# Sparse attention on one core: the next batch's rows loaded ahead and its projections placed beside the mix of branches, with PSUM copies and the row normalization on ScalarE

**Profile.** The page is one execution under the profiler, slowest core; times in us unless marked ns, Lnnn a source line. Parts: engine busy times, 40 slices in busy tenths (PEclk is TensorE's granted clock), DMA queues, the critical chain, the costliest instruction groups (busy, mean ns, idle before and its releaser), DMA issues. The chain is left out here.

```text
span 6318.8 us, 143584 instructions
## 1 busy us (share of the span) xinstructions
PE 5043.5 (80%) x47932; PEld 3253.4 (51%) x47932; DVE 4382.2 (69%) x8850; ACT 2715.4 (43%) x4034; POOL 1175.1 (19%) x2987
## 2 busy tenths in 40 slices
PE   4888788788878779769967995897699576786799
PEld 2555555455555545445644664565456434444455
DVE  4887788698788835478758765876687465666455
ACT  2554454455445412135633662464356443453421
POOL 2101110100111100104411440243044211221100
PEclk8888788888878889879978996998799788988999
DMA  3443444244244320010101101010101111111300
GB/s 80 96 95 78 108 97 109 79 95 99 72 117 97 85 57 14 27 41 26 28 24 39 29 22 51 20 27 19 47 25 27 43 61 55 47 49 64 99 14 14
DMA packets 216452, 359.42 MB, mean 57 GB/s; under 512 B 59492, under 2 KB 129140, under 8 KB 214660
## 3 DMA queue, kind: packets, MB, share of 16 engines
q1 hardware_dynamic: 215940, 352.58, 21.0%
HBM read 131.84 MB, written 66.65 MB: 31 GB/s over the span
## 5 line engine op out<-in xcount | busy, mean ns | idle before, releaser
L963 ACT ACTIVATE n_PT<-n_PS 128x1024 f32<-128x1024 f32 (+1 forms) x768 | 776.7, 1015 | 319.8 <-PE n_PS L865 146.6
L1021 DVE TENSOR_REDUCE n_mp<-n_PS 128x1 f32<-128x512 f32 (+3 forms) x1536 | 738.7, 550 | 111.6 <-PE n_PS L817 76.8
L728 POOL TENSOR_SCALAR_AFFINE_SELECT n_PT<-n_PT 128x256 f32<-128x256 f32 (+2 forms) x2048 | 652.5, 346 | 857.3 <-ACT n_PT L963 811.6
L1524 PE MATMUL s_PS<-s_RX,s_RB 64*128 64x192 f32 x4096 | 566.9, 434 | 137.8 <-DVE s_E L1918 71.2
L1524 PEld LDWEIGHTS s_PS<-s_RX,s_RB 64*128 64x128 f32 x4096 | 467.6, 253 | 269.4 <-issue 172.0
L1021 DVE TENSOR_REDUCE a_mp<-a_PS 128x1 f32<-128x512 f32 (+3 forms) x768 | 381.2, 551 | 187.1 <-PE a_PS L817 167.5
L1762 ACT ACTIVATE s_E<-s_PS 128x512 f32<-128x512 f32 x512 | 277.8, 595 | 441.1 <-PE s_PS L1513 440.5
L252 PE MATMUL m_ps<-m_xT,m_W 128*128 128x512 f32 x1024 | 464.5, 596 | 2.5 <-DVE m_Wd L431 2.5
L817 PE MATMUL n_PS<-n_KT,n_QT 112*128 112x512 bf16 (+3 forms) x1536 | 424.7, 339 | 45.2 <-DVE n_mp L1021 17.5
L1918 DVE TENSOR_TENSOR s_E<-s_E,s_PS 128x512 f32<-128x512 f32 x512 | 333.2, 681 | 176.9 <-ACT s_Btok L1773 174.7
L883 PE MATMUL n_PS<-n_PT,n_Vst 128*9 128x128 f32 x12288 | 418.5, 277 | 37.1 <-POOL n_PT L728 27.0
(11 more groups left out here) (482 smaller groups left out, 10263.8 us busy)
## 6 DMA issues: line engine op xcount, KB each, us to landing
s_CS<-s_AK SPq DMA_DIRECT2D x1024, 128.0 KB, 2.4
s_tauB<-s_tau_rows SPq DMA_DIRECT2D x272, 128.0 KB, 2.5
n_QT<-n_mst SPq DMA_DIRECT2D x128, 128.0 KB
n_q_parts<-n_QpT SPq DMA_DIRECT2D x48, 256.0 KB
n_QT<-n_q_parts SPq DMA_DIRECT2D x128, 96.0 KB
s_DR<-s_decays SPq DMA_DIRECT2D x512, 3.0 KB
s_DW<-s_decays SPq DMA_DIRECT2D x512, 3.0 KB
s_xs_rows<-s_Y SPq DMA_DIRECT2D x4, 2048.0 KB, 8.1
```

The costliest lines, as they stand in the source:

```text
L728: return self.pool.affine_select(out=x, in_=x, compare_op=ALU.is_ge, fill=0.0, base=base, pattern=[[0, n] for n in shape[:-1]] + [[sign, s ...
L963: act.activation(self.PT[g % 2][:, u, 0:n], self.ubuf(at)[:, 0:n], ACT.Exp).then_inc(self.s["P_taken"], 1)
L1021: ins = dve.tensor_reduce(self.mp[:, k0 // 4, 0, i:i + 1], bank[:, col:col + kn * P], AX, ALU.max)
L1524: mm = pe.matmul(GB[1 - k % 2][:, hh, c, :], RB[q][r, t:t + P], RX[q][r, 2 * k + c, :], start=True, stop=True)
```

**Starting point.**

- measured, median of 3: 6319.26 us (6318.66 to 6326.13)
- the profiled execution: 6320.65 us, span 6318.8 us
- TensorE busy: 5043.5 us (80%)
- VectorE busy: 4382.2 us (69%)
- ScalarE busy: 2715.4 us (43%)
- GpSimd busy: 1175.1 us (19%)
- stretch 4392 to 4434 us: TensorE, VectorE, ScalarE busy: 15.11, 15.65, 6.89 of 42 us, granted clock 0.62
- stretch 4434 to 4500 us: the same: 40.52, 43.46, 9.95 of 66 us, granted clock 0.69
- stretch 4580 to 4960 us: the same: 354.07, 278.22, 220.68 of 380 us, granted clock 0.98

**Computes.**

```python
qkv = x @ w_qkv                                  # 32 query heads, 8 key/value heads, head size 8
ck = relu(kb @ k_cw1 + k_cb1) @ k_cw2 + k_cb2    # keys compressed in blocks of 16 rows; cv likewise
c_out = softmax(mask(q . ck)) . cv               # branch 1: compressed
sel_idx = top_k(softmax(mean_g(q . ck)), 8)      # which blocks a row may read
rq, rk = rope(q), rope(k)
f_out = softmax(rq . rk over chosen blocks) . v  # branch 2: selected
s_out = softmax(rq . rk over a window of 64) . v # branch 3: window
gates = sigmoid(x @ w_gate + b_gate)
out = (gates[0] * c_out + gates[1] * f_out + gates[2] * s_out) @ w_out
x3 = layernorm(x + out)
```

**Modification.** The heads take a `tail`: TensorE turns the next batch's rows (loaded during the heads into the storage of `QpT`) after its last score work, and ScalarE copies them. The loop is peeled: preparation of batch 0 stands ahead of it, and an iteration runs chunks, heads, and then the end of its batch interleaved with the preparation of the next. ScalarE takes the projections out of PSUM (the gates go to a buffer `graw`, to which VectorE adds the bias in one instruction) and applies the normalization with a scale and a shift for each row. `xin` is loaded a second time for the residual. The last batch has its own copy of the iteration's code.

```diff
-    def pe_heads(self):
+    def pe_heads(self, tail=None):
...
         self.pe_body(False, True)
+        if tail:
+            tail()
         pe.wait_ge(self.s["PV_copied"], self.pc["PV_copied"].next())
...
-        xT = Oc[:, :, :].rearrange("p c d -> p (c d)").rearrange("p (k t) -> p k t", k=KD)
-        OT = QTf
+        xT = QTf
+        OT = pt1[:, 4096:6144].rearrange("p (k t) -> p k t", k=KD)
+        Qp = sb("Qp", [P, 3, KD, T], BF16)
+        QpT = [Qp[:, i] for i in range(3)]
+        xnext = Qp[:, 0:2].rearrange("p a k t -> p (a k t)").bitcast(F32).rearrange("p (c d) -> p c d", d=D)
...
+        def batches(eng, body, *cursors):
+
+            with loop(eng, BATCH - 1, *cursors) as b:
+                body(b, True)
+            for c, _ in cursors:
+                c.base, c.n = c.base + c.n, 0
+            body(BATCH - 1, False)
... SyncE
+                    if more:
+                        sp.dma_start(xnext, x_v[b + 1]).then_inc(s["x_loaded"], 16)
...
+                def body(b, more):
+                    heads(b, more)
+                    if more:
+                        rows_first()
                     sp.wait_ge(s["res"], res.next())
                     sp.sem_inc(apart, 1)
                     sp.dma_start(o_v[b], xin[:, :, :]).then_inc(s["stored"], 16)
+                    if more:
+                        parts()
                     sp.wait_ge(s["stored"], sto.next(16))
                     sp.sem_inc(apart, 1)
+                    if more:
+                        sp.dma_start(xin[:, :, :], x_v[b + 1]).then_inc(s["x_again"], 16)
... TensorE: turn_x uses banks 4 to 6; inputs, outputs, prepare, chunks are the code of before
+                def body(b, more):
+                    chunks()
+                    A.pe_heads(turn_x if more else None)
+                    if more:
+                        inputs()
+                    outputs()
+                    if more:
+                        prepare(True)
+                    else:
+                        pe.wait_ge(s["out_taken"], outt.next(4))
... in prepare
+                    if done:
+                        pe.wait_ge(s["out_taken"], outt.next(4))
+                        pe.sem_inc(apart, 1)
                     pe.wait_ge(s["kv_grouped"], kvl.next())
... ScalarE
+                def inputs():
+                    for c in range(NT):
+                        act.wait_ge(s["tok_ready"], tokr.next())
+                        tok = bank(4 + c % 2)
+                        act.activation(QKV[:, c, 0:QW], tok[:, 0:QW], ACT.Copy, scale=SCALE)
+                        act.copy(QKV[:, c, QW:], tok[:, QW:QW + 2 * DK])
+                        ins = act.copy(graw[:, c, :], tok[:, QW + 2 * DK:WN])
...
+                    if done:
+                        act.wait_ge(s["LN_ready"], lnr.next())
+                        for c in range(NT):
+                            ins = act.activation(xin[:, c, :], xin[:, c, :], ACT.Identity, bias=shift[:, c, :], scale=rl[:, c, :])
+                        ins.then_inc(s["res"], 1)
... VectorE
+                def normal():
                     dve.wait_ge(s["std"], std.next())
                     dve.reciprocal(rl[:, :, :], rl[:, :, :]).then_inc(A.s["own_dve"], 1)
                     dve.wait_ge(A.s["own_dve"], own.next())
-                    dve.tensor_tensor(xin[:, :, :], xin[:, :, :], mv[:, :, 0:1].broadcast_to([P, NT, D]),
-                                      ALU.subtract).then_inc(A.s["own_dve"], 1)
+                    dve.scalar_tensor_tensor(out=shift[:, :, :], in0=mv[:, :, 0:1], scalar=-1.0, in1=rl[:, :, :],
+                                             op0=ALU.mult, op1=ALU.mult).then_inc(s["LN_ready"], 1)
...
+                def body(b, more):
...
+                    A.dve_heads()
+                    mix(b)
+                    if more:
+                        rotate()
+                    results()
+                    if more:
+                        group()
+                    normal()
+                    if more:
+                        parts()
```

More of the change, by code:

```diff
@@ L2182, in nsa_stage @@
         halfm = sb("halfm", [P, 2])
-        imp = [sb(f"imp{i}", [P, KV, NB]) for i in range(2)]
+        both = sb("imp", [P, 2, KV, NB])
+        imp = [both[:, i] for i in range(2)]
+        graw = both[:, :, :, :].rearrange("p i k m -> p (i k m)")[:, 0:3 * NT * NH].rearrange("p (c e) -> p c e", c=NT)
         mr = pt1[:, 5632:6144].rearrange("p (k m) -> p k m", m=NB)
@@ L2212, in nsa_stage @@
         rl = sb("rl", [P, NT, 1])
+        shift = sb("shift", [P, NT, 1])
         eps5 = sb("eps5", [P, 1])
[L2214 removed]
+        names = ("const cdma x_loaded x_again tok_copied LN_ready transposed xT_copied tok_ready tok_taken kv_stored kv_loaded kv_grouped qT_ready qT_copied "
                  "kb_ready kb_taken hid_ready hid_done ck_ready ck_taken rows_ready "
@@ L2280, in _, with heads @@
                               .then_inc(s["parts_stored"], 16)
+                def heads(b, more):
                     sp.wait_ge(s["parts_stored"], pst.next(18 * 16))
@@ L2485, in _, with outputs, prepare @@
                     pe.wait_ge(s["tok_taken"], tokt.next(2))
+                    pe.sem_inc(apart, 1)
+                def outputs():
+                    pe.wait_ge(s["mixed"], mixed.next())
+                    pe.sem_inc(apart, 1)
+                    for j in range(4):
+                        k, h = j // 2, j % 2
+                        for c in range(4):
+                            mm = pe.transpose(bank(j)[:, c * P:(c + 1) * P], Oc[:, h * 4 + c, k * P:(k + 1) * P],
+                                              identf[:, :])
+                        mm.then_inc(s["OT_ready"], 1)
+                    pe.wait_ge(s["OT_copied"], OTc.next(4))
+                    pe.sem_inc(apart, 1)
+                    for c in range(NT):
+                        for k in range(KD):
+                            mm = pe.matmul(bank(4 + c // 2)[:, (c % 2) * D:(c % 2 + 1) * D],
+                                           OT[:, k, c * P:(c + 1) * P], Wo[:, k, :], start=(k == 0), stop=(k == KD - 1))
+                        if c % 2:
+                            mm.then_inc(s["out_ready"], 1)
+                def prepare(done):
                     for j in range(4):
@@ L2555, in _ @@
                     pe.sem_inc(apart, 1)
[L2556 to L2571, removed]
+                def body(b, more):
[8 more added lines that the diff above has]
+                        pe.wait_ge(s["out_taken"], outt.next(4))
+                turn_x()
+                inputs()
+                prepare(False)
+                batches(pe, body, (xl, 16), (trc, 4), (tokt, 8), (qTc, 4), (rop, 1), (prep, 2), (kvl, 1), (kbt, 1), (hidd, 2),
+                        (ckt, 1), (csub, 2 * NT), (isub, NT), (cexp, 2 * NT), (ptc, 5 * NT), (ofc, NT), (oct_, NT), (msr, NT),
+                        (mixed, 1), (OTc, 4), (outt, 4), *A.pe_totals(NH, True))
             @block.scalar
@@ L2586, in _ @@
                         act.wait_ge(s["transposed"], tr.next())
[L2587 to L2606, removed]
-                        act.activation(imp[c % 2][:, :, 0:nj], imp[c % 2][:, :, 0:nj], ACT.Exp, scale=0.25)\
-                           .then_inc(s["i_exp"], 1)
@@ new lines, in between @@
+                def between(done, more):
+                    if more:
+                        inputs()
+                    if done:
+                        for j in range(4):
+                            k, h = j // 2, j % 2
+                            act.wait_ge(s["OT_ready"], OTr.next())
+                            act.copy(OT[:, k, h * 512:(h + 1) * 512], bank(j)).then_inc(s["OT_copied"], 1)
+                    if more:
+                        act.wait_ge(s["gate_raw"], grw.next())
+                        act.activation(GT[:, :, :, :].rearrange("p c h e -> p c (h e)"), graw, ACT.Sigmoid)\
+                           .then_inc(s["gate_ready"], 1)
+                        for j in range(4):
+                            k, h = j // 2, j % 2
+                            act.wait_ge(s["qT_ready"], qTr.next())
+                            act.copy(QTf[:, k, h * 512:(h + 1) * 512], bank(j)).then_inc(s["qT_copied"], 1)
+                    if done:
+                        act.wait_ge(s["var"], var.next())
+                        act.activation(rl[:, :, :], mv[:, :, 1:2], ACT.Sqrt, bias=eps5[:, 0:1]).then_inc(s["std"], 1)
+                    if more:
+                        act.wait_ge(s["hid_ready"], hidr.next())
+                        act.activation(hid, bank(4), ACT.Relu, bias=b1[:, 0:1]).then_inc(s["hid_done"], 1)
+                        act.wait_ge(s["hid_ready"], hidr.next())
+                        act.activation(hidE[:, :, :, 1:NB], bank(5).rearrange("p (k o m) -> p k o m", k=KV, o=1)[:, :, :, 0:NB - 1]
+                                       .broadcast_to([P, KV, 2, NB - 1]), ACT.Relu, bias=b1[:, 1:2]).then_inc(s["hid_done"], 1)
```

(177 more changed lines are left out.)

220 lines of the change are left out of this document (66 added, 154 removed).

**Estimate beforehand.** The prediction took the serial chains in three seams between batches as the bound. Each falls from 90.8 to 47 us, net 43 after about 1 us for turning, 129 us for three, giving 6190 us, range 6174 to 6214.

**Effect.** The kernel now needs 2.2% less time.

| | before | after |
|---|---|---|
| median | 6322.69 us (4 runs, 6318.66 to 6326.69) | 6180.51 us (4 runs, 6174.48 to 6189.88) |
| ratio to before | | 0.9777, 95% interval 0.9763 to 0.9791 |
| span of the profiled execution | 6318.8 us | 6188.0 us |

The kernel became faster by 142 us. The forecast was 6190 us in a range of 6174 to 6214 us.

What follows compares the result with a forecast made beforehand.

Steps and rivals of the forecast that it cites:

- The seams between the batches are serial chains and set what the change is worth: Three seams between sparse-attention batches: a serial chain with no engine at its limit, 90.8 us from mix end to compressed scores.
- Net 43 us saved in each seam, 129 in all: Each seam falls by 44 us, less about 1 us for turning rows earlier: net 43, or 129 for three.
- Projections beside the mix, ending about 2 us after it: Seam start: projections of 15.24 us run beside the 14.82 us mix, ending about 2 us after it with ScalarE's last copies.
- Bias, V copy and rotation 12.4 us, residual and statistics 6.6, regrouping with scale and shift 5, splits and compressed keys 20.7: Seam after the projections: these steps follow in turn, reaching 14.4, 21, 26 and 47 us after the mix ends.
- From the end of the mix to the scores 47 us: Whole new seam, from mix end to the next batch's first compressed scores: 47 us, down from 90.8.
- Turning the rows ahead of the last values costs 1 us: End of the heads: turning the next rows there costs about 1 us, since TensorE idles 1.90 us for GpSimd anyway.
- The first batch pays 1 us for the bias, and the last gains 1 us from normalizing on ScalarE: Outside the three seams: first batch 1 us slower for the separate bias, last batch about as much faster through ScalarE's normalization.
- The way to a slower kernel, code and slots that cost more than 129 us: Second code copy and squeezed-in work make engines wait over 129 us, ending at about 6335 us; chance of slower 0.02.

**Why the prediction was right.**

A seam here is counted from the start of the mix of branches, or where it says so from its end, to the first compressed scores of the next batch. The claims of the prediction, one by one:

- **The seams between the batches are serial chains and set what the change is worth: right, and this is the main cause.** From the start of the mix to the next batch's first scores the three seams took 317.6 us together and take 180.2 us now. That is 137.4 of the 142 us that the median fell, from 6322.69 to 6180.51. The rows are there when TensorE comes to them, so its wait of 20.96 us for the store and the load is gone, and turning and projecting lie beside the heads' end and the mix instead of after the store.
- **Net 43 us saved in each seam, 129 in all: right, a little low.** The traces have 45.8 us a seam on average, and 46.7 us for each period from mix to mix (579.4 before, 532.8 after).
- **Projections beside the mix, ending about 2 us after it: the overlap is right, the size was off.** They took 13.05 us and not 15.24, and with ScalarE's copies they ended 1.2 us before the mix. The mix took 14.3 us; the 14.82 us that the prediction gave it are TensorE's wait for it. The granted clock was 1.00 from 4298.7 to 4311.6 us, and TensorE came to them from its matmuls. In the kernel before it had waited 20.96 us and then only turned the rows, and its first chunk took 3.6 us at a granted clock of 0.50. Two altered kernels agree: after a wait of 15.32 us and the turning the projections took 15.52 us, and after waits of only 1.25 and 0.84 us, with turning and projections placed right behind the output projection, 13.12 us.
- **Bias, V copy and rotation 12.4 us, residual and statistics 6.6, regrouping with scale and shift 5, splits and compressed keys 20.7: right in the main.** Measured in the third seam: 11.0, 6.6 (4324.41 to 4331.04), 4.1 and 21.4 us. The first term was too large mostly because its 11.4 us, read from the kernel before, still hold VectorE's last PSUM copies (4448.69 to 4449.48), which ScalarE now makes. The output projection hid behind the rotation.
- **From the end of the mix to the scores 47 us: right for the first two seams (47.6 and 46.6 us) by luck, as two errors cancel.** The straight-line work takes 43.0 us, as the third seam shows, some 4 us less than forecast (2 of them the projections, the rest the terms above). And the prediction didn't have the jump back to the loop's start, which costs the first two some 4 us each. Before, the jump came ahead of the 21 us wait for the rows, and the scores began 0.2 us after VectorE's last split. With the iterations written out all seams take 42.2 to 42.9 us.
- **Turning the rows ahead of the last values costs 1 us: wrong in sign.** Its 2.20 us lay in time in which TensorE was idle before. The last 96 value matmuls of the heads, which come behind it, took 2.81 us instead of 4.06 to 4.48, so the mix begins 1.3 to 1.7 us sooner, counted from the last window scores (10.7 us instead of 11.9 to 12.3). With the turning moved behind the mix they took 4.44 us again in the third seam. In the changed kernel's own last batch, which has no next rows to turn, they took 5.31 us after a wait of 1.93 us.
- **The first batch pays 1 us for the bias, and the last gains 1 us from normalizing on ScalarE: small, and the second mostly not seen.** From its first load to its first scores the first batch took 0.6 us more (92.1 us, was 91.5). The last gained 0.4 us: from the merging of the statistics to the store of the rows it was 6.03 us and is 5.60 us, and the program after the last mix took 1.8 us more all the same. A single ScalarE instruction over 256 elements took 592 ns (median of 32), and eight in a row 4.05 us, where VectorE's two took 2.29 us each. The Trainium skill, "ScalarE: Activation LUTs", section "What ACT_TABLE_LOAD costs", has a fixed part plus 0.833 ns an element, and about 93 ns more for each scale or bias that is read from memory. From its figures 256 elements with both come to an estimated 585 ns, which the trace agrees with.
- **The way to a slower kernel, code and slots that cost more than 129 us: it did not come.** The loop's jump does show, at some 4 us in two seams.

Where the gain comes from is shown by undoing parts. With the rows loaded early and ScalarE's copies and normalization kept, but the seam otherwise serial, the kernel took 6268.34 us and its seams 85.4 us on average, against 105.9 before. With the output projection also placed behind the rotation, but turning and projections after the mix, it took 6249.99 us and 81.2 us. With everything, 60.0 us. So of the 137 us in the seams, 61 belong to the early load and what came with it (rows freed from the statistics, the normalization and the store, and the work given to ScalarE), 12 to the output projection's place, and 64 to turning and projecting beside the end of the heads and the mix. The ratios to before (0.9918, 0.9876, 0.9777) give 52, 27 and 63 us, each uncertain by some 13 to 17 us.

Most of what the place beside the mix is worth hangs on ScalarE emptying PSUM. With these copies back on VectorE the kernel took 6230.87 us and its seams 74.7 us on average, so that 14.6 of 21.2 us a seam were lost, and TensorE stood for 12.38 us with both banks full. With the normalization back on VectorE it took 6192.05 us, too close to be told apart by time; the traces have 2.8 to 4.7 us a seam.

Open: with the iterations written out, the first two periods from mix to mix were 10.9 and 13.5 us shorter than in the changed kernel, while the third was 1.2 us longer. Of this their seams explain 4.7 and 4.4 us, the chunks of compressed attention (first scores to the first score matmul of the heads) 3.9 and 6.2, and the heads the rest. In the changed kernel the chunks took 94.3 and 97.2 us behind a jump and 92.1 without one, and in the kernel before 92.3 to 92.4. So the looped batches pay more than the 4 us in the seam; what the extra time is wasn't tried.

**What to carry to other kernels.**

Between two batches, add up the chain engine by engine rather than the waits alone: here the hidden 21 us wait for the rows, together with the work given to ScalarE, made up less than half of the gain, and the rest came from laying TensorE's work beside VectorE's. Work moved beside another engine's also needs a free engine to empty its PSUM banks, or it stops when they are full, here after two chunks. When a seam gets short, look at what used to hide in its waits, such as the loop's jump, and keep TensorE at work up to a short burst that ends the chain.

**What the runs showed that was not expected.**

**A jump back costs TensorE about 4 us where no wait covers it.** In the looped seams of the changed kernel the first scores began 4.8 and 4.0 us after VectorE's last split, in the straight one 0.5 us, and with the iterations written out 0.2 us in the first seam. The Trainium skill, "Runtime: NRT & Kernel Launch", section "Instruction fetch mechanics", says that a taken branch to code outside the engine's small instruction window has to fetch that code first. The runs agree: the queues that load instructions moved packets in both looped seams (from 3286 to 3289 and from 3819 to 3826 us) and none in the straight one (from 4350 to 4358 us). With the iterations written out one such packet moved in the first seam (from 3276 to 3284 us), without a wait for code. The stores alone don't make the wait, as the data queue was busier in the straight seam (99.2%) than in the looped one (77.2% from 3284 to 3292 us). Whether they lengthen it isn't shown.

**Filling a wait made the work after it faster.** In the kernel before TensorE was idle for 1.38 and 1.90 us around the last turning of outputs, and the granted clock from 4375.6 to 4381.8 us was 0.72. In the changed kernel, with the rows turned just before, it was 1.00 from 4294.2 to 4298.7 us. The stretches of the two kernels over those last values (us, then busy time of TensorE, its weight loads, VectorE, ScalarE and GpSimd, granted clock, transfers), the kernel before first:

```profile
4375.60:4381.80 6.20, 5.10 (x100) 4.30 (x100) 0.00 (x0) 0.60 (x2) 0.00 (x0) 0.72 0.01 3
```

```profile
4294.20:4298.70 4.50, 3.43 (x101) 3.18 (x102) 0.00 (x0) 0.59 (x1) 0.00 (x0) 1.00 0.03 7
```

A clock of 1.00 is the level of 2.4 GHz and 0.50 that of 1.2 GHz; 0.72 is a stretch that holds both. The Trainium skill, "TensorE: Matmul & The Clock Gate", section "What's actually happening", says that the low level is the default and that activity releases it, and both stretches agree. The changed kernel shows the other side as well, in its last batch, where nothing is turned and TensorE waits again. Its granted clock from 4820.0 to 4825.4 us was 0.50:

```profile
4820.05 5.31 PE L883 MATMUL n_PS<-n_PT,n_Vst 128*9 128x128 f32 x96 [1.93 <-POOL n_PT L728]
```

With the PSUM copies back on VectorE, TensorE's first matmuls after its wait of 12.38 us ran at 0.50, too (from 4325.9 to 4329.5 us).
